# Folding the masked attention's weights inside the quantised feed-forward stage, and splitting feed-forward weights earlier

## The edit

The products that fold the masked attention's weights move from the start of that attention into the quantised feed-forward, one unit a batch, between the turn and the product down, in the bank of the product down. ScalarE copies a unit to a buffer, and GpSimd makes both halves from it. The last subtraction of the quantised row goes from VectorE to ScalarE. The load of Wo moves one stage ahead. The norm block before layer 2's feed-forward makes the high and low parts of the first weight unit and of the first group of x. In the modulated feed-forward the product with A is made at the start of the causal attention, the copy of B is split at its end, the modulation is made group by group, and VectorE takes half of the first low parts. In the last attention VectorE prepares the biases ahead of clearing the pads.

```diff
...
+                    if split:
+                        dve.wait_ge(x_hi.sem, x_hi.at(0, 1))
+                        dve.tensor_tensor(XLO[:, 0, :, :], XNT[:, :, 0:GT], XHI[:, 0, :, :].bitcast(F32), ALU.subtract).then_inc(x_lo.sem, 1)
...
+                        def w_low(n):
+                            cols = slice(n * HALF // 2, (n + 1) * HALF // 2)
+                            return pool.tensor_tensor(WLO[:, 0, cols], unit[:, cols], WHI[:, 0, cols].bitcast(F32), ALU.subtract)
                         for g in range(TURNS):
                             ln_rstd(pool, ln_var.at(0, g + 1), g * GROUP, GROUP).then_inc(ln_power.sem, 1)
+                            if split and g == 1:
+                                pool.wait_ge(w_hi.sem, w_hi.at(0, 1))
+                                w_low(0)
+                            if split and g == 2:
+                                w_low(1).then_inc(w_lo.sem, 1)
+                        if split:
+                            pool.wait_ge(w_hi.sem, w_hi.at(0, 2))
+                            w_low(2)
+                            w_low(3).then_inc(w_lo.sem, 1)
...
+                    if split:
+                        act.wait_ge(w_loaded[fs].sem, 32)
+                        for j in range(2):
+                            act.copy(WHI[:, 0, j * HALF:(j + 1) * HALF], unit[:, j * HALF:(j + 1) * HALF]).then_inc(w_hi.sem, 1)
...
+                        if split and g == 2:
+                            act.wait_ge(xnT_sb.sem, xnT_sb.at(0, KD))
+                            act.copy(XHI[:, 0, :, :], XNT[:, :, 0:GT]).then_inc(x_hi.sem, 1)
...
+                    if causal:
+                        pe.wait_ge(a2_gain.sem, a2_gain.at(0, 1))
+                        for g in range(TURNS):
+                            for k in range(KD):
+                                ins = pe.matmul(PS[g][0:MODK, :], wk(s, "a2", KD)[:, k, :], XNT[:, k, g * GT:(g + 1) * GT],
+                                                start=(k == 0), stop=(k == KD - 1))
+                            ins.then_inc(a2_ps.sem, 1)
+                        pe.wait_ge(a2_sb.sem, a2_sb.at(0, TURNS))
...
-                    dve.memset(qp[:, :, :, MR:SL].bitcast(F32), 0.0)
-                    dve.memset(kp[:, :, :, MR:SL].bitcast(F32), 0.0).then_inc(zeroed.sem, 1)
-                    dve.wait_ge(zeroed.sem, zeroed.at(0, 1))
-                    dve.wait_ge(pool_step.sem, pool_step.at(0, VINIT))
+                    def clear_pads():
+                        dve.memset(qp[:, :, :, MR:SL].bitcast(F32), 0.0)
+                        dve.memset(kp[:, :, :, MR:SL].bitcast(F32), 0.0).then_inc(zeroed.sem, 1)
+                        dve.wait_ge(zeroed.sem, zeroed.at(0, 1))
+                    if not seg:
+                        clear_pads()
+                        dve.wait_ge(pool_step.sem, pool_step.at(0, VINIT))
                     if seg:
                         dve.wait_ge(w_loaded[s].sem, 32)
-                        for r in range(3):
-                            dve.tensor_copy(kp[:, r, :, MR:MR + NM], w(s, "segc").unsqueeze(1).broadcast_to([P, NH, NM]))
-                        for r in range(3):
-                            for a in range(2):
-                                ins = dve.tensor_copy(v1[:, r, :, a * (V // 2) + HD],
-                                                      w(s, "segc")[:, 2 * a:2 * a + 1].broadcast_to([P, NH]))
                         ch = Chain(dve, dve_step)
                         ch.step(dve.memset(SEGT[:, :].bitcast(F32), 0.0))
...
                         ch.close()
+                        dve.wait_ge(pool_step.sem, pool_step.at(0, VINIT))
                         dve.sem_inc(gained.sem, 1)
+                        clear_pads()
+                        for r in range(3):
+                            dve.tensor_copy(kp[:, r, :, MR:MR + NM], w(s, "segc").unsqueeze(1).broadcast_to([P, NH, NM]))
+                        for r in range(3):
+                            for a in range(2):
+                                dve.tensor_copy(v1[:, r, :, a * (V // 2) + HD], w(s, "segc")[:, 2 * a:2 * a + 1].broadcast_to([P, NH]))
                     else:
...
-                    pe.wait_ge(w_loaded[s].sem, 32)
-                    for n in range(UNITS):
-                        if n == 8:
-                            pe.wait_ge(wo_loaded[0].sem, 16)
-                        if n >= 8:
...
-                    pe.wait_ge(w_lo.sem, w_lo.at(0, UNITS))
...
-                        w_high(0, 0)
-                        x_high(0)
-                        w_high(0, 1)
+                        if not split:
+                            w_high(0, 0)
+                            w_high(0, 1)
+                            x_high(0)
...
-                        w_low(1, 0, 0)
-                        x_low(1, 0)
-                        w_low(2, 0, 1)
+                        if not split:
+                            w_low(1, 0, 0)
...
+                    def first_low():
+                        dve.wait_ge(w_hi.sem, w_hi.at(0, 2))
+                        dve.tensor_tensor(WLO[:, 0, HALF:], raw[0][:, HALF:], WHI[:, 0, HALF:].bitcast(F32), ALU.subtract).then_inc(w_lo.sem, 1)
+                        dve.wait_ge(x_hi.sem, x_hi.at(0, 1))
+                        dve.tensor_tensor(XLO[:, 0, :, :], XNT[:, :, 0:GT], XHI[:, 0, :, :].bitcast(F32), ALU.subtract).then_inc(x_lo.sem, 1)
+                    last = slice(64, MODK)
...
-                                          ALU.subtract).then_inc(qk_pad.sem, 1)
+                        mch.n = 2 * g
+                        m, mh = (t[:, g * GT:(g + 1) * GT] for t in (MODT, MH))
+                        mch.link(dve.tensor_tensor(m, m, A2T[:, g * GT:(g + 1) * GT], ALU.mult))
+                        mch.link(dve.tensor_copy(mh, m))
+                        dve.tensor_tensor(mh[last, :], m[last, :], mh[last, :].bitcast(F32), ALU.subtract).then_inc(qk_pad.sem, 1)
+                        if g == 0:
+                            first_low()
+                    if not mod and not split:
+                        first_low()
...
+                    for n in range(FOLDS):
+                        hi, lo = folded(n)
+                        pool.wait_ge(f_sb.sem, f_sb.at(0, n + 1))
+                        pool.tensor_copy(hi, FOLD[:, n % 2, :]).then_inc(f_hi.sem, 1)
+                        pool.wait_ge(f_hi.sem, f_hi.at(0, n + 1))
+                        pool.tensor_tensor(lo, FOLD[:, n % 2, :], hi.bitcast(F32), ALU.subtract).then_inc(f_lo.sem, 1)
...
+                    def fold(n):
+                        if n == 0:
+                            pe.wait_ge(w_loaded[2].sem, 32)
+                        if n == 8:
+                            pe.wait_ge(wo_loaded[0].sem, 16)
+                        if n:
+                            pe.wait_ge(x_done.sem, x_done.at(0, n))
+                        bank = PS[7]
+                        if n < 8:
+                            part, k = divmod(n, 2)
+                            for c in range(4):
+                                h = 4 * part + c
+                                ins = pe.matmul(bank[:, c * P:(c + 1) * P], wqT[:, h * DIM + k * P:h * DIM + (k + 1) * P],
+                                                wkT[:, h // 2 * P:(h // 2 + 1) * P], start=True, stop=True)
+                        else:
+                            g = n - 8
+                            ins = pe.matmul(bank[:, :], wvT[:, g * P:(g + 1) * P],
+                                            WO[:, 2 * g:2 * g + 2, :].rearrange("p h n -> p (h n)"), start=True, stop=True)
+                        ins.then_inc(f_ps.sem, 1)
                     def gate_up(b):
                         if b >= 2:
...
-                        if b:
-                            pe.wait_ge(x_done.sem, x_done.at(0, b))
+                        pe.wait_ge(f_sb.sem, f_sb.at(0, b + 1))
...
                         turn_hidden(b)
+                        fold(b)
                         project_down(b)
...
                     def hidden_out(b):
+                        act.wait_ge(h_clip.sem, h_clip.at(0, b + 1))
+                        if b >= 2:
+                            act.wait_ge(pT_ps.sem, pT_ps.at(0, b - 1))
+                        act.activation(HQ[:, b % 2, 0:HID0], Y[:, b % 2, :], ACT.Identity, bias=SHIFT[:, 1:2]).then_inc(o_tok.sem, 1)
                         act.wait_ge(pT_ps.sem, pT_ps.at(0, b + 1))
                         if b >= 2:
                             act.wait_ge(down_ps.sem, down_ps.at(0, b - 1))
                         act.copy(HT[:, b % 2, :], PSB[6][:, 0:HID0P]).then_inc(pT_sb.sem, 1)
+                        act.wait_ge(f_ps.sem, f_ps.at(0, b + 1))
+                        if b >= 2:
+                            act.wait_ge(f_lo.sem, f_lo.at(0, b - 1))
+                        act.copy(FOLD[:, b % 2, :], PS[7][:, :]).then_inc(f_sb.sem, 1)
...
-                        ch.link(dve.tensor_scalar(Y, H, hinv, MAGIC, ALU.mult, ALU.add))
```

(81 more changed lines are left out.)

100 lines of the change are left out of this document (38 added, 62 removed).

## The program it belongs to

```python
# layer 0 feed-forward: ternary weights, activations rounded to 8 bits
def bitlinear(x, w):
    return jnp.einsum('bsd,hd->bsh', act_quant(x), weight_quant(w))
h = jax.nn.silu(bitlinear(x, w1)) * bitlinear(x, w3)
return bitlinear(h, w2)
# layer 1 attention: 16 heads of 128, 8 key-value heads, a mask on the keys
q, k, v = text @ Wq, vision @ Wk, vision @ Wv
attn = softmax(where(mask, q @ k.T / scale, -inf))
return (attn @ v) @ Wo
# layer 1 feed-forward: causal attention gives a low-rank modulation
mod = 0.1 * tanh(attention(rmsnorm(x, ln1_w)) @ A)
h = rmsnorm(x, ln2_w)
gate = silu(h @ W_in.T + mod * (h @ A) @ B)
return x + gate * (h @ W_up.T) @ W_down.T
# layer 2 feed-forward
return silu(x @ w_gate) * (x @ w_up) @ w_down
# layer 3 attention: two key segments, layer norm on the heads of q and k
```

## Baseline

| What | us |
|---|---|
| median of three runs | 2557.39 (2554.24 to 2568.17) |
| the profiled execution: its time, its span | 2558.21, 2556.5 |
| quantised stage: round of one batch, VectorE | 4.62 |
| of it on VectorE: H (two instructions), maximum, three small ones, Y, clip, HQ, add | 1.07, 0.89, 0.51, 0.59, 0.53, 0.53, 0.48 |
| of it on TensorE: products up, turn, product down, the short case | 1.36, 0.51, 0.83 |
| the same, the long case | 2.55, 0.82, 1.46 |
| of it on ScalarE: silu (two), copy of the turned row | 1.00, 0.80 |
| a weight unit of 128x512: TensorE, ScalarE copy | about 0.9, 0.59 |
| GpSimd subtraction of 128x512, of 128x1536 | 1.29, 3.43 |
| busy share of the span: TensorE, VectorE, ScalarE, GpSimd | 88%, 65%, 44%, 27% |

### One profiled run, no edit

The page is one execution under the profiler, slowest core; times in us unless marked ns, Lnnn a source line. Parts: engine busy times, 40 slices in busy tenths (PEclk is TensorE's granted clock), DMA queues, the critical chain, the costliest instruction groups (busy, mean ns, idle before and its releaser), DMA issues. The chain is left out here.

```text
span 2556.5 us, 46417 instructions
## 1 busy us (share of the span) xinstructions
PE 2255.3 (88%) x15966; PEld 1834.5 (72%) x15967; DVE 1670.3 (65%) x3860; ACT 1119.0 (44%) x2336; POOL 696.8 (27%) x624
## 2 busy tenths in 40 slices
PE   5999666999993999898799999969769997899998
PEld 3677444999993777587599899858647776756667
DVE  5777687788886444467688888756747764522227
ACT  2565643444441555221677777622136652122211
POOL 2000101333321000221555555432245513410014
PEclk7999887999996999899899999979879995999999
DMA  2000121100001000000100000010000004311112
GB/s 87 6 6 5 51 81 66 54 10 4 9 1 66 1 1 1 6 1 33 67 6 6 5 4 2 1 36 1 4 3 7 5 2 188 130 42 45 45 42 83
DMA packets 36730, 77.41 MB, mean 30 GB/s; under 512 B 8816, under 2 KB 29936, under 8 KB 33472
## 3 DMA queue, kind: packets, MB, share of 16 engines
q1 hardware_dynamic: 33472, 66.62, 7.4%
q0 software_dynamic: 3072, 8.39, 1.0%
HBM read 58.48 MB, written 16.52 MB: 29 GB/s over the span
## 5 line engine op out<-in xcount | busy, mean ns | idle before, releaser
L1032 DVE TENSOR_REDUCE nmax<-PS 128x4 f32<-128x512 f32 (+1 forms) x320 | 169.1, 579 | 158.6 <-PE PS L781 156.2
L236 POOL TENSOR_TENSOR LNR<-LNV,MHALF 128x4 f32<-128x4 f32 (+4 forms) x48 | 41.4, 862 | 486.8 <-DVE LNV L230 485.8
L1154 ACT ACTIVATE pT<-PS 128x512 f32<-128x512 f32 x256 | 150.0, 600 | 41.9 <-PE PS L804 40.8
L2650 PE MATMUL PS<-EXP_routed,XT_routed 128*128 x312 | 142.5, 600 | 2.3 <-DVE XT_routed L2727 2.3
L2071 ACT ACTIVATE H<-PS 128x512 f32<-128x512 f32 x64 | 38.3, 599 | 230.7 <-PE PS L2002 230.7
L825 PE MATMUL PS<-pT,vs 128*32 128x128 f32 (+1 forms) x2048 | 123.9, 286 | 0.5 <-ACT avT L1164 0.4
L649 POOL TENSOR_TENSOR hrstd<-hvar,MHALF 128x16 f32<-128x16 f32 x32 | 92.5, 2906 | 109.6 <-DVE hvar L996 109.6
L437 PE MATMUL PS<-IDENT,xn 128*128 128x128 f32 x224 | 43.9, 381 | 86.9 <-DVE xn L367 49.0
L1286 POOL TENSOR_TENSOR WREG<-WREG,STAT 128x512 f32<-128x512 f32 x64 | 66.6, 1040 | 186.2 <-DVE STAT L1404 186.2
L1136 ACT CAST qT<-PS 128x512 fp32r<-128x512 f32 x96 | 56.3, 586 | 131.1 <-PE PS L740 131.0
L2002 PE MATMUL PS<-XHI,WHI 128*128 128x512 f32 x256 | 102.3, 400 | 12.1 <-POOL WLO L2080 11.7
(11 more groups left out here) (399 smaller groups left out, 7466.7 us busy)
## 6 DMA issues: line engine op xcount, KB each, us to landing
EXP_routed<-experts SPq DMA_DIRECT2D x8, 1536.0 KB, 11.8
WREG<-weights SPq DMA_DIRECT2D x4, 1536.0 KB, 8.4
rows_in<-ZERO SPq DMA_DIRECT2D x1, 4992.0 KB, 16.2
XG_routed<-rows_in SPq DMA_DIRECT2D x39, 128.0 KB, 2.0
rows_out<-Y_routed SPq DMA_DIRECT2D x39, 128.0 KB, 1.7
WREG<-weights SPq DMA_DIRECT2D x2, 2129.0 KB, 11.0
WREG<-weights SPq DMA_DIRECT2D x2, 2048.5 KB, 9.7
WREG<-wo SPq DMA_DIRECT2D x2, 2048.0 KB, 8.8
```

What stands on the lines that cost most here:

```text
L1032: ins = dve.tensor_reduce(dst, S[:, :, lo:hi], AX, ALU.max, negate=True)
L1154: act.activation(pT[:, u % PB, :], PS[2 + u % 2][:, :], ACT.Exp, scale=float(HD) ** -0.5).then_inc(p_exp.sem, 1)
L2650: ins = pe.matmul(bank[:, :], XT[:, c % 3, k, :], EXP[:, bass.ds(off + (which * GU + k * UH), UH)], start=(k == 0), stop=(k == KD - 1))
```

## A guess before measuring

TensorE waits for preparations at four stage starts; VectorE bounds the quantised stage, then TensorE after the change. 14.5 + 7.5 + 10.5 + 3.5 - 3 = 33 us less gives 2524 us, 8 times in 10 between 2512 and 2540.

## Measured

The kernel now needs 1.5% less time.

The changed kernel takes 2523.22 us (four runs, 2520.32 to 2528.73) where the kernel before takes 2561.48 (four runs beside them): ratio 0.9846, 95% interval 0.9818 to 0.9874, 38.3 us less.

The account below looks back on a forecast made before the run.

Parts of the forecast that it names:

- The fold leaves the path: Masked attention's start: folding before the first query product (428.67 to 445.92) goes, about 2.5 us stays; 14.5 us saved.
- The modulated feed-forward: Its start, 1043.07 to 1058.63 before the first product, should shrink to about 8 us; 7.5 us saved.
- The plain feed-forward: Its start: TensorE's 11.69 us of idle time shrinks to about 1; 10.5 us saved.
- The last attention: Its start: VectorE's preparation begins before its memsets and its 1.93 us wait; 3.5 us saved.
- The quantised stage costs 3 us: VectorE loses 0.53 us a batch, but TensorE takes over the bound; 3 us charged for all 16 batches.
- The chain on TensorE: Quantised round: products up, turn, unit, ScalarE's copy and product down in one bank, with handoffs about 4.5 us.
- GpSimd's interference: Quantised stage: GpSimd's added copy and subtraction, about 2 us a batch, run just when VectorE rounds.
- The way to the other side: Quantised round grows to 7 us through TensorE's long durations and GpSimd holding VectorE; 16 batches cost 38 us, kernel 2562 us.

## Afterwards

### Why the prediction was right in its sum, and where it was wrong

The main cause of the measured 38.3 us is that four stages no longer begin with preparations for which TensorE waits; the folding of the masked attention's weights is the largest of them. From the first power of the norm block ahead of it (GpSimd's instruction that makes the first group's factor) to its first query product the time fell from 31.50 to 16.49 us. With the folding moved alone the same stretch took 16.5 us and the kernel 2545.36 us; with the other starts changed alone it took 2538.29 us, both against 2565.37 for the kernel before beside them. The forecast was 33 us less, 2524 us; it came out at 2523.22, from a median of before that was 2561.48 beside it and 2557.39 when the forecast was made. In two profiles of equal clock the terms that the forecast had come to 33.5 us (15.0 + 7.6 + 7.8 + 3.6 - 0.5), but two of them missed by 2.7 and 2.5 us in opposite directions and cancel.

**The fold leaves the path, forecast 14.5 us.** Right: 15.0 us (17.4 against the second profile of the kernel before, where the stretch took 33.86). Of that, 1.5 to 2.7 us came back in the attention's loop behind it, which the forecast did not have. From the first query product to the power of the next norm the loop took 343.2 us in each of the three profiles with the folding products right ahead of it (twice the kernel before, once the kernel with the other starts alone) and 344.7 to 345.9 us in the five with the folding moved. The first 34 us after the first query product, window of the kernel before, and then of the changed one (granted clock is the last but two number):

```profile
446.00:480.00 34.00, 31.37 (x241) 30.32 (x242) 24.24 (x42) 16.22 (x28) 12.20 (x15) 0.95 0.26 110
```

```profile
430.00:464.00 34.00, 31.01 (x218) 30.26 (x218) 22.44 (x38) 14.30 (x24) 12.17 (x16) 0.86 0.40 149
```

Before, the folding products ran right ahead of the loop, and the mean clock was 0.95 of 2.4 GHz; now TensorE comes out of a block in which it was busy 7.6 of 16 us at a granted clock of 0.50, and the mean is 0.86 (0.90 in another profile of the same kernel, where the loop paid 1.5 us). As an estimate from these windows, 34 us at 0.09 less clock are 3.1 us and at 0.05 less 1.7 us, close to the 2.7 and 1.5. So the products that were taken away ahead of the loop probably kept TensorE at its higher clock there. The window moves more data as well (149 against 110 GB/s), and the two were not separated. The Trainium skill, "TensorE: Matmul & The Clock Gate", section "What's actually happening", says that the throttled state is the default and that activity lifts it; these windows agree with that, while the fall to 0.51 in the first attention happened with TensorE busy 15.91 of 16 us.

**The modulated feed-forward, forecast 7.5 us.** Right: from its low weights to its first product 14.0 us became 6.4, 7.6 less. The forecast called the product with A, moved to the causal attention's start, free there. It is not: that attention's first evicted projection came 12.27 us after its first memset instead of 11.56 (13.95 with the other starts changed alone). The attention's time as a whole does not show it. From its clearing of vs to the feed-forward's start it took 240.2 to 244.0 us in the five profiles with that product in it and 240.8 to 243.5 in the three without, so the 1.6 us that it was shorter in the two profiles compared here are no proof of a gain.

**The plain feed-forward, forecast 10.5 us.** Too much: 7.8. The idle time ahead of its first product fell from 11.69 to 1.08 us, nearly as forecast. What was missed is that the work moved into the norm block ahead of it does not vanish there: GpSimd's last two quarters of the low weights ran beside VectorE's last normalisation, which took 4.12 us instead of 1.38. With GpSimd held back until that was done it took 1.38 again, but the first product came only 0.8 us earlier, because GpSimd's work then ended later.

**The last attention, forecast 3.5 us.** Right: 12.53 us became 8.92.

**The quantised stage costs 3 us, because TensorE takes over the bound.** Wrong in its mechanism for the steady rounds, and too much. In those VectorE kept the bound: its steps follow one another with no gap, and the round is their sum, 4.34 us against 4.62 before. It followed that sum wherever it was changed: with the last rounding step put back on VectorE the round grew to 5.72 us and the stage by 15.8 us, and with GpSimd's work moved from the clip to Y it became 4.41. The chain on TensorE (products up, turn, the unit and the copies, product down) was counted at 4.5 us; in the trace it comes round in 4.34, of which the turn waits 0.14 us, behind the end of the products up, for the rounded row. So it is close behind, at about 4.2 us by this estimate, but behind. Only in the second and third round, with TensorE's long durations, did the forecast chain bound: VectorE waited 2.18 and 1.65 us for the product down, and the rounds took 6.33 and 5.79 us. GpSimd's interference was right in kind: it costs the clip 0.28 us a round. The steady rounds save about 0.28 us each, and behind the last batch the last unit and its copy lie on the path (2.3 us). The stage ends 0.5 to 0.9 us longer than before.

**The way to the other side** (a quantised round of 7 us for all 16 batches, and the kernel at 2562 us) did not come. By the forecast's own terms it gives 2559 us, as the 3 us of the stage are counted in it a second time. Its first half came in two rounds out of 16. Its second half, VectorE held by GpSimd, was seen in full once: with one step more on VectorE, Y took 1.69 us instead of 0.59.

**What the sum did not have.** Stretches outside these starts were 0.4 to 2.8 us shorter or longer, some 5 us less in all (-1.0, -2.3, +0.4, +0.4, -2.8), and the norm ahead of the causal attention 1.1 us. The -2.3 is 0.7 more in the modulated feed-forward, whose modulation is now made group by group, and 2.9 less in the attention behind it. Most stretches vary between profiles: the last one, 441.8 and 441.5 us in the kernel before, took 439.3 and 439.0 in the two profiles of the changed kernel, and 443.4 with the folding alone. One does not: that attention, from the last power of the norm ahead of it to the first of the norm behind it, took 460.9 and 460.7 us in the two profiles of the kernel before and 457.7 to 458.6 in all six of kernels with any part of the change, though its code is the same. What moves these stretches was not tested. With the two terms that cancel they make the closeness of 2524 and 2523.22 luck in good part: the gain was forecast at 33 us and is 38 to 40.

### What to carry to other kernels

In this kernel the work that a stage did before its loop was paid in full, 15.0 us for the folding; the same work inside an earlier stage cost 0.5 to 0.9 us there, as TensorE and ScalarE had gaps in every round that VectorE bounded, and 1.5 to 2.7 us in the loop behind its old place. So look for a stage in which the engine that does the work has gaps in every round, and count what the move does to the neighbours. Do not count VectorE and GpSimd as two independent engines where both work from SBUF to SBUF: Y and the clip ended here only 0.37 to 0.39 us after GpSimd's instruction, whatever they take alone. Before two spans are compared, compare the granted clock over a stretch that the change does not touch; two single profiles here understated the gain by 9 us.

### What the runs showed of the hardware

VectorE's Y (128x704, from SBUF to SBUF) takes 0.59 us alone and 1.69 us when GpSimd's subtraction (1.26 us) starts with it. In every round of the quantised stage in which Y or the clip was lengthened, whether to 0.81, 0.94, 1.47 or 1.69 us, it ended 0.37 to 0.39 us after the instruction of GpSimd beside it. The maximum over H (0.89 us) kept its duration beside GpSimd's copy, and so did the add and H, which read PSUM, beside its subtraction. The Trainium skill, "SBUF — State Buffer", section "SBUF: two separate sides", describes the port pair of the two engines as "an exclusive lock, not a bandwidth split"; the 1.69 us agree with it, and so does the clip of 0.81 us beside a copy that itself went from 0.61 to 0.88 us. Which of two that start together is held, these rows do not settle: Y's record starts 0.05 us ahead of the subtraction's, and Y is the one that was long.

TensorE's granted clock fell to half for some 20 us in an attention that both kernels run alike, with TensorE busy 4.66 of the 5 us ahead of it and 15.91 of the 16 us in it, in some executions and not in others. The two profiles of each kernel differ by 9.0 and 10.1 us of span with it and without it.
